# Attention stages: SyncE issues the rows of the maxima, the next pass of maxima begins one step sooner, and one chunk stands ahead of a step's first scores

**Profile.** The page is one execution under the profiler, slowest core; times in us unless marked ns, Lnnn a source line. Parts: engine busy times, 40 slices in busy tenths (PEclk is TensorE's granted clock), DMA queues, the critical chain, the costliest instruction groups (busy, mean ns, idle before and its releaser), DMA issues. The chain is left out here.

```text
span 5971.6 us, 228626 instructions
## 1 busy us (share of the span) xinstructions
PE 4989.9 (84%) x95234; PEld 3060.8 (51%) x95234; DVE 4734.2 (79%) x9569; ACT 3288.6 (55%) x6845; POOL 2746.1 (46%) x2368
## 2 busy tenths in 40 slices
PE   5888888766887858888888888888888888888886
PEld 2222222232333326666666666666666666666663
DVE  5777777556665667889998999889988998898884
ACT  1455555432444435666666666666666666666664
POOL 0000000000000036677777777777777777777772
PEclk9999999887999978999999999999999999999997
DMA  4000000021111010011111110011111111110010
GB/s 117 12 12 17 11 17 12 33 87 29 18 18 24 13 51 25 28 28 39 35 28 28 38 34 27 25 35 39 28 28 34 39 28 28 35 37 27 25 28 29
DMA packets 89271, 186.22 MB, mean 31 GB/s; under 512 B 19158, under 2 KB 45718, under 8 KB 88470
## 3 DMA queue, kind: packets, MB, share of 16 engines
q1 hardware_dynamic: 84188, 182.96, 11.5%
q10 hardware_dynamic: 4896, 0.84, 0.1%
HBM read 54.15 MB, written 27.26 MB: 14 GB/s over the span
## 5 line engine op out<-in xcount | busy, mean ns | idle before, releaser
L371 DVE TENSOR_REDUCE a_mpart<-a_pr 128x1 f32<-128x512 f32 (+2 forms) x1904 | 1104.4, 628 | 481.1 <-PE a_pr L456 281.6
L612 ACT ACTIVATE a_probs<-a_ps 128x1024 f32<-128x1024 f32 (+3 forms) x896 | 802.3, 932 | 909.5 <-PE a_ps L474 454.8
L1563 ACT ACTIVATE w_probs<-w_pa,w_nm,w_rqs 128x64 f32<-128x64 f32 x3072 | 984.3, 437 | 0.0
L474 PE MATMUL a_ps<-a_QS,a_KS 128*128 128x512 bf16 (+3 forms) x1792 | 520.4, 376 | 260.3 <-ACT a_probs L612 151.1
L1556 ACT ACTIVATE w_sq<-w_pr 128x512 f32<-128x512 f32 x768 | 461.1, 613 | 448.7 <-DVE w_sinb L1701 448.0
L456 PE MATMUL a_pr<-a_KS,a_QS 128*128 128x512 bf16 (+2 forms) x1904 | 633.3, 383 | 88.2 <-DMA a_QS<-a_norows 79.3
L338 POOL COPY a_V<-a_vals 128x288 f32 (+1 forms) x32 | 14.3, 455 | 1436.0 <-PE a_po L492 1435.9
L1268 POOL TENSOR_TENSOR w_sinb<-w_sinb,w_tabk 128x512 f32<-128x512 f32 x384 | 489.5, 1275 | 322.9 <-DVE w_sinb L1701 322.9
L1268 POOL TENSOR_TENSOR w_sinb<-w_sinb,w_tabq 128x512 f32<-128x512 f32 x384 | 524.7, 1366 | 149.8 <-DVE w_sinb L1701 149.8
L1294 POOL TENSOR_TENSOR w_probs<-w_probs,w_rden 128x512 f32<-128x512 f32 x384 | 405.4, 1056 | 353.9 <-DVE w_rden L1722 345.9
L1433 PEld LDWEIGHTS w_pa<-w_probsT,w_Vp 32*64 32x64 f32 x24576 | 497.9, 138 | 132.1 <-issue 118.9
(11 more groups left out here) (223 smaller groups left out, 9813.0 us busy)
## 6 DMA issues: line engine op xcount, KB each, us to landing
w_Vp<-w_V SPq DMA_DIRECT2D x192, 384.0 KB, 3.5
w_Vp<-w_V SPq DMA_DIRECT2D x192, 128.0 KB, 3.4
a_QS<-q_parts SPq DMA_DIRECT2D x34, 384.0 KB
a_KS<-k_parts SPq DMA_DIRECT2D x34, 384.0 KB
q_parts<-a1p_part SPq DMA_DIRECT2D x48, 128.0 KB, 1.8
k_parts<-a1p_part SPq DMA_DIRECT2D x48, 128.0 KB, 1.8
q_parts<-a2p_part SPq DMA_DIRECT2D x48, 128.0 KB, 1.8
k_parts<-a2p_part SPq DMA_DIRECT2D x48, 128.0 KB, 1.8
```

What stands on the lines that cost most here:

```text
L371: nc.vector.reduce_max(mpart[:, h, qt, kc:kc + 1], p_r[:, at["chunk", k] % 3, 0:width], AX_X).then_inc(max_read, 1)
L474: mm = nc.tensor.matmul(p_s[:, pair, e, c0:CH], KS[:, b, h, kt * P:(kt + 1) * P], QS[:, b, h, q0:(hq + 1) * CH], start=True, stop=True)
L612: nc.scalar.activation(probs[:, s % 2, 2 * pair:2 * pair + 2, c0:CH], p_s[:, pair, :, c0:CH], ACT.Exp, scale=SM_SCALE).then_inc(exped, 1)
L1563: op = nc.scalar.activation(probs[:, g, t, c, :], s_of(g)[:, t, c, :], ACT.Exp, bias=nm[:, g, t, c:c + 1], scale=scale_of(g)[:, t, c:c + 1])
```

**Old kernel.**

| | us |
|---|---|
| median of 3 runs (5982.48 to 5992.41) | 5983.15 |
| span of the profiled execution, from its first to its last instruction | 5971.6 |
| TensorE busy | 4989.9 (84%) |
| VectorE busy | 4734.2 (79%) |
| ScalarE busy | 3288.6 (55%) |
| GpSimd busy | 2746.1 (46%) |

**Reference program.**

```python
# first attention layer (no mask)
scores = jnp.einsum('bhtd,bhsd->bhts', q, k) * scale
attn = jax.nn.softmax(scores.astype(jnp.float32), axis=-1)
y = jnp.einsum('bhts,bhsd->bhtd', attn, v)

# second attention layer
scores = jnp.einsum('bhqd,bhkd->bhqk', q, k)
causal = jnp.tril(jnp.ones((s, s), dtype=bool))
scores = jnp.where(causal, scores, -jnp.inf)
attn = jax.nn.softmax(scores / jnp.sqrt(jnp.float32(hd)), axis=-1)
ctx = jnp.einsum('bhqk,bhkd->bhqd', attn, v)
```

**Patch.** It has three parts, in both attention stages.

1. The three transfers of the maxima's rows (`rows_of`) are issued by SyncE instead of ScalarE. SyncE waits for `m_split` for group g+1 and issues them ahead of its wait for the scores of group g and the load that follows.
2. `LEAD = 3`: a pass of maxima begins in step NS-3 of the group before instead of NS-2, and its last step, with the turn of the maxima, is NS-4 instead of NS-3. In the full attention the five-chunk steps become 14, 2, 6 and 10, and step 12 is the one without chunks. In the causal one the shares become 8, 3 and 1 chunks (steps 9, 10, 11), then 5, 6, 3, 1, 6, 5, 5, 5 (steps 0 to 7), none in step 8. They were 6 and 2 (steps 10, 11), then 5, 4, 3, 2, 6, 6, 5, 4, 5 (steps 0 to 8), none in step 9.
3. In a step's order on TensorE the first chunk, with the wait for its bank, stands ahead of the wait for the first pair's exponentials. Before the first scores only the second chunk's bank is still waited for.

```diff
-        turn_steps = [NS - 2, NS - 1, *range(NS - 2)]
+        LEAD = 3
+        AHEAD = tuple(range(NS - LEAD, NS))
+        turn_steps = [*AHEAD, *range(NS - LEAD)]
...
-            if s == NS - 3:
+            if s == turn_steps[-1]:
                 ring.append(("rows", 0))
...
+                def rows_of(g):
+
+                    sp.wait_ge(m_split, g + 1 + FIRST)
+                    for j in range(3):
+                        r = KROWS + j
+                        sp.dma_start(QS[r:r + 1, g % BUFS, :, :].rearrange("p h t -> p (h t)")
+                                     .rearrange("p (r c) -> p r c", c=P),
+                                     mrow[:, j, :]).then_inc(m_stored, 16)
+
                 for g in range(BUFS):
                     load(g, g)
+                rows_of(0)
                 for g in range(BUFS, GROUPS + 1):
+                    rows_of(g - BUFS + 1)
                     sp.wait_ge(scores, 2 * NS * (g - BUFS + 1) + FIRST)
                     load(g % GROUPS, g % BUFS)
...
                 def step(s, g, b, v, vb, loads):
                     hq, kt, c0 = steps[s]
                     todo = list(share[s])
+                    if s == AHEAD[0]:
+                        pe.wait_ge(operands[vb], loads * 48)
+                    for k in todo[0:1]:
+                        bank_free(("chunk", k), v)
+                        max_chunk(k, vb)
                     pe.wait_ge(exped, g * (2 * NS) + (2 * s + 1) + FIRST)
-                    if s == NS - 2:
-                        pe.wait_ge(operands[vb], loads * 48)
                     if s == NS - 1:
                         pe.wait_ge(m_stored, (g + 2) * 48)
-                    for k in todo[0:2]:
+                    for k in todo[1:2]:
                         bank_free(("chunk", k), v)
                     next_score(s, g, b, 0)
-                    for k in todo[0:2]:
+                    for k in todo[1:2]:
                         max_chunk(k, vb)
...
-                    if s == NS - 3:
+                    if s == turn_steps[-1]:
                         turn_maxima(v + 1)
...
             @block.scalar
             def _(act):
-                def rows_of(par, g):
-
-                    act.wait_ge(m_split, g + 1 + FIRST)
-                    for j in range(3):
-                        r = KROWS + j
-                        act.dma_start(QS[r:r + 1, par, :, :].rearrange("p h t -> p (h t)")
-                                      .rearrange("p (r c) -> p r c", c=P),
-                                      mrow[:, j, :]).then_inc(m_stored, 16)
...
-                    if s == NS - 2:
-                        rows_of((b + 1) % BUFS, g + 1)
```

More of the change, by code:

```diff
@@ L326, in load @@
                     sp.dma_start(QS[KROWS:KROWS + 3, b, :, :], norows[:, :, :]).then_inc(operands[b], 16)
+                def rows_of(g):
[5 more added lines that the diff above has]
+                                     mrow[:, j, :]).then_inc(m_stored, 16)
                 for g in range(BUFS):
                     load(g, g)
+                rows_of(0)
                 for g in range(BUFS, GROUPS + 1):
+                    rows_of(g - BUFS + 1)
                     sp.wait_ge(scores, 2 * NS * (g - BUFS + 1) + FIRST)
                     load(g % GROUPS, g % BUFS)
+                for g in range(GROUPS - BUFS + 2, GROUPS + 1):
+                    rows_of(g)
+                sp.wait_ge(m_stored, (GROUPS + 1) * 48)
             @block.gpsimd
@@ L418, in _ @@
                 finish_maxima(0)
-                for s in (NS - 2, NS - 1):
+                for s in AHEAD:
                     for k in share[s]:
                         half_max(k, 1)
-                for s in range(NS - 2):
+                for s in range(NS - LEAD):
                     step(s, 0, 0)
@@ L427, in _ @@
                         for s in turn_steps:
-                            step(s, v - 1 if s >= NS - 2 else v, v)
+                            step(s, v - 1 if s in AHEAD else v, v)
                 normalise(GROUPS * 2 - 1, 1, place(GROUPS - 1))
@@ L562, in _ @@
                         for s in turn_steps:
-                            if s >= NS - 2:
+                            if s in AHEAD:
                                 step(s, v - 1, b, v, (b + 2) % BUFS, i + (1 + (b + 2) // BUFS))
@@ L566, in _ @@
                                 step(s, v, (b + 1) % BUFS, v, (b + 2) % BUFS, None)
-                for s in (NS - 2, NS - 1):
-                    kt = steps[s][1]
+                for s in AHEAD:
                     g = GROUPS - 1
@@ L598, in keep_out, with step @@
                     nc.scalar.copy(osum[:, :], p_o[:, :]).then_inc(o_kept, 1)
-                def step(s, g, b):
+                def step(s, g):
                     hq, kt, c0 = steps[s]
-                    if s == NS - 2:
-                        rows_of((b + 1) % BUFS, g + 1)
                     for pair in range(PAIRED):
@@ L616, in _ @@
                 act.wait_ge(ones_set, 1 + FIRST)
-                rows_of(0, 0)
                 for s in range(NS):
-                    step(s, 0, 0)
+                    step(s, 0)
                 with act.Fori(0, (GROUPS - 1) // BUFS) as i:
@@ L622, in _ @@
                         for s in range(NS):
-                            step(s, i * BUFS + (b + 1), (b + 1) % BUFS)
+                            step(s, i * BUFS + (b + 1))
                 keep_out(GROUPS * 2 - 1, GROUPS * NS)
-                act.wait_ge(m_stored, (GROUPS + 1) * 48)
 def finish(nc, A, tag, XT, X0, attn, ident, center, ones, eps, low_rank):
```

**After the run.** The kernel now needs 2.4% less time.

| | before | after |
|---|---|---|
| median | 5984.55 us (4 runs, 5982.48 to 5992.41) | 5838.61 us (4 runs, 5822.66 to 5857.54) |
| ratio, 95% interval | | 0.9758 (0.9731 to 0.9784) |
| span of the profiled execution | 5971.6 us | 5855.6 us |
| full attention | 1009.3 us | 941.8 us |
| causal attention | 770.6 us | 696.8 us |

The forecast was 5846 us. The stage lengths are the first start to the last end of the instructions of each stage's code. The two attention stages together lost 67.5 + 73.8 = 141.3 us; 137 were forecast. The medians differ by 145.9 us. The profiled execution of the changed kernel is its slowest; its windowed layers, in which nothing was changed, lasted 24 us longer.

The account below looks back on a forecast made before the run. TensorE, VectorE and three banks set each group's pitch, plus a turn where TensorE waits for ScalarE. Savings of 70 + 62 + 5 = 137 us bring the 5971.6 us span to 5835, the median to 5846; range 5830 to 5918.

Parts of the forecast that it names:

- The sum of blocks: Full attention: one group's blocks and turn add up to 58.3 us before and 53.5 after, -4.7 a group.
- five chunks: Full attention: the first chunk fills a bank pause, so these blocks take 3.57 us instead of 3.79, -0.9 a group.
- behind step 15: Full attention: ScalarE's copy and exponential hold the block after this now four-chunk step, which stays 3.79 us.
- The turn: Full attention, turned rows to next weighing's end: 4.16 us instead of 9.54, -5.4, without ScalarE's wait, clock staying up.
- rival 1: At the turns TensorE's clock falls all the same, 2.1 us in each of 30 groups; 5908 us, chance 0.08.
- its sign of being wrong: A clock of 0.50 behind the turn was listed among the observations that would make the forecast wrong.
- Rival 2: At the turn TensorE stays held and ScalarE saves only its 1.79 us of issue, 57 us; 5926 us, chance 0.05.
- Rival 3: The maxima's rows land late behind the next load, losing 110 of the 137 us; 5956 us, chance 0.04.
- the cover of 3.0 and 1.7 us: Time between the rows' landing, 5.3 us after the turned rows, and their need at 8.3, or 7.0 in causal groups.
- Rival 4: The chunk ahead of the scores makes steps serial, 0.43 us each; 6014 us, slower, chance 0.04.
- The walk: Causal stage, step by step: period 40.1 us from 44.20, -4.1 a group, -62 us in 15 groups.
- The 11.5 us: Amount by which the median stands above the profiled span, taking the forecast from 5835 to 5846 us.

Follow-up runs that it names:

- rows_by_scalar: The changed kernel with the transfers of the maxima's rows given back to ScalarE; 5986.66 us, ratio 1.0013 to the kernel before.
- rows_alone: The kernel before with only the rows' transfers moved to SyncE; 5861.8 us, ratio 0.9806 to the kernel before.
- the hint: The changed kernel with a prefetch hint at the back edge of VectorE's attention loops; 5825.01 us, ratio 0.9746 to the kernel before.
- copy_and_hint: The changed kernel with ScalarE's copy of finished sums behind its step's second exponential and a prefetch hint on VectorE's loop; 5777.75 us, ratio 0.9673.
- rows_bank_third: copy_and_hint with the bank ring padded ahead of the turned rows, so the next pass's third chunk takes their bank; 5786.81 us, ratio 0.9663.
- changed_again: The changed kernel run once more, unaltered, to find its spread; 5837.0 us, ratio 0.9766 to the kernel before.

**Why the prediction was right.**

**The bound and the split of a group.** The sum of blocks that gave 58.3 us for the kernel before gave 53.5 for the changed one; 53.45 was measured. Single blocks agree as well: turn 4.16 forecast, 4.26 measured from the row above; the others were measured as forecast, five chunks 3.57, behind step 15 3.79, behind step 7 3.59 (3.60 forecast), four chunks 2.92 to 2.93.

**The turn.** -5.4 us was the main term, and -5.3 came. rows_by_scalar (no gain without part 1) and rows_alone (four fifths of it with part 1 only) show that it hangs on part 1. Behind the pause of 1.34 us the clock stayed at 1.00 at every turn from one group to the next of the full attention, so rival 1 fell there. In the causal stage it dropped behind the four turns with the loop's delay, which the prediction did not have; there its sign of being wrong, a low clock behind the turn, did appear. The Trainium skill (TensorE: Matmul & The Clock Gate, A second HAM failure mode) has a kernel in which short pauses pull the clock down and up again. In the full attention here 1.34 us did not, and 1.34 with 2.66 behind it did; in the causal stage one of 1.64 us, behind a shorter one of 0.28 us, did.

**Rival 2, only the issue time.** It gave 5926. Its rule (the Trainium skill, DMA: Bandwidth & Descriptors, Issuing engines are not separate DMA queues) is true of the transfer: its issue takes 1.79 us on SyncE as on ScalarE. But the gain was not in the issue alone, which is worth 57 us by the forecast's own sum: rows_alone gained 116. ScalarE also waited for a semaphore ahead of it, and exponentials that needed nothing of it stood behind.

**Rival 3, late rows.** With the earlier start TensorE waited for them once in the whole profile, for 1.1 us. In the full attention the start a step later did not cost either, since `LEAD = 2` has the shorter period there. In the causal stage `LEAD = 2` brought a wait of 1.4 us, and the common period did not move. So the cover of 3.0 and 1.7 us that part 2 was to give shortened neither common period.

**Rival 4, slower.** It fell: the four-chunk blocks are 2.92 to 2.93 with the first chunk ahead and without.

**What was mis-sized.** The causal stage was to lose 62 us in 15 groups and 2 more around them; it lost 73.8. The walk took the turn of the full attention, with the first chunk behind the split, for both. In the causal ring it is the third chunk whose bank waits for the split. So two chunks and the scores of pair 0 stand ahead of the pause, between these two rows of TensorE's timeline in the changed kernel:

```profile
1564.56 0.28 PE L482 MATMUL a_pr<-ident,a_mcol 128*32 128x128 f32 x1
...
1566.18 0.38 PE L490 MATMUL a_ps<-a_QS,a_KS 128*128 128x256 bf16 x2 [0.78 <-DVE a_mrow L402]
```

So step 9's weighing ended 2.94 us behind the turned rows (at 1567.50) and not 3.47. The walk also had steps 10 and 5 too long by 0.1 and 0.2; the other steps differ by hundredths. Together they make the common period 38.97 instead of 40.1.

**What was missing.** The loop's delay: VectorE's first instructions behind its back edge come 2.97 us late. In the kernel before, VectorE stood idle 4.87 us at the turn anyway, as its timeline at the turn of the earlier trace rows shows:

```profile
750.81 1.29 DVE L371 TENSOR_REDUCE a_mpart<-a_pr 128x1 f32<-128x512 f32 x2 [4.87 <-PE a_pr L456]
```

There every third group is 0.3 to 0.7 us longer in the causal stage and none in the full attention. The change took the cover away, and 4 x 1.6 + 4 x 2.6 = 17 us became visible. A causal group costs more of it than a full one, and it is in the causal ones that the clock falls as well.

**What was luck.** This and the mis-sized causal walk had opposite signs: 67.5 us instead of 73 in the full attention, 73.8 instead of 64 in the causal one. Without the loop's delay the causal stage would have lost 84 us (686.6 us with the hint), 20 more than forecast. So the mechanism and the full attention's sum were right, but that the total came within 4 us of 137 is in part two errors of 17 and 20 us that cancel. The 11.5 us that the forecast put between span and median were mostly scatter: each execution of the changed kernel lasts only 1.9 us longer than its span. The forecast of the median stands all the same, since it comes to 137 us less than the median before.

**What to carry to other kernels.**

An engine that issues transfers behind a wait of its own holds up everything that stands behind them in its stream: look at what the engine could do in that time, not at how long the issue takes. A second part that is there only to cover for the first (here the earlier start) should be measured without it: it gained nothing. When a stall is removed, search what else lay inside it, here a loop's back edge and a bank handed over late. And a chain across three engines (copy, exponential, scores) is best cut by asking which of its links only stands in front of another by the order of the code.

**What the runs showed of the hardware that was not expected.**

The windowed layers, with the same instructions in every run, lasted between 3767.8 and 3796.4 us in the twelve profiles. Their sums by window, of copy_and_hint and then of rows_bank_third:

```profile
1946.00:5713.80 3767.80, 3267.24 (x86016) 2450.39 (x86016) 3294.68 (x7021) 2313.34 (x5673) 2685.12 (x2308) 0.95 0.11 32
```

```profile
1941.80:5738.20 3796.40, 3303.76 (x86016) 2475.88 (x86016) 3294.93 (x7021) 2316.87 (x5673) 2687.46 (x2308) 0.94 0.11 32
```

VectorE, ScalarE and GpSimd are busy for the same time to within 4 us; TensorE is busy 36.5 us longer, at a lower granted clock. The four runs of the changed kernel stand in the same order: 5822.66, 5834.31, 5842.91 and 5857.54 us at mean clocks of 0.948, 0.947, 0.943 and 0.939. So the spread goes with TensorE's granted clock. In the twelve profiles the windowed layers' own clock runs from 0.949 in the shortest to 0.936 in the longest. Why it falls more often in one execution than in another these runs don't tell. It means that two kernels that differ in the attention stages by less than some 20 us can only be told apart by the stages' own lengths, which repeated within 1.1 us.

A second thing: VectorE's loop branch cost about 3 us in this kernel, 2.97 us between two of its instructions. Of the three groups unrolled in a loop body, the one behind the branch had the long period: up to 2.7 us above the others in the first profile of the changed kernel (41.7 against 38.97 us in the causal stage) and up to 3.5 in changed_again.

A third: how long TensorE pauses does not by itself tell whether its clock falls. Behind one of 1.88 us in the windowed layers it was 1.00, and behind one of 1.64 us at a causal turn of the changed kernel it was 0.58.
